# Two heads at a time in the last group of each attention of an eight-core Trainium2 kernel

## The chip, the cores and the metric

The kernel runs on the 8 cores of one Trainium2 chip, each core on one sample of the batch, with no exchange between cores. The metric is the device time of the slowest core in microseconds (us), the median of several executions. A core has five engines with queues of their own: PE (TensorE: products and transposes; PEld is its weight load), DVE (VectorE), ACT (ScalarE), POOL (GpSimd) and SP (SyncE, which here only asks for transfers). Each queue runs in order: an instruction that waits holds up all behind it.

## The reference

Eight layers, each as `x = x + layer(layernorm(x), ...)`, on `x` of 128 tokens by 512. Four of them matter here.

```python
x = x + _L1_xattn_ref(_layernorm(x), ctx_4096, Wq, bq, Wkv, bkv, Wo, bo)     # attention 0
x = x + _L1_ffn_ref(...); x = x + _L2_xattn_ref(...); x = x + _L2_ffn_ref(...)  # the experts part
x = x + _L3_xattn_ref(_layernorm(x), ctx_4096, Wq, Wk, Wv, Wd)               # attention 1
x = x + _L3_ffn_ref(_layernorm(x), w1, w2, w3)                               # last layer
```

Both attentions have 32 query heads in 8 groups of 4; a group shares one key and one value head of width 128. Per head: `softmax(q k^T * scale) v`, all heads then through the output weights. Attention 0 adds biases to q, k and v; attention 1 rotates q and k by position and masks what lies ahead. The last layer is `silu(x @ dq(w1).T) * (x @ dq(w2).T) @ dq(w3).T`, where `dq` first brings each weight to a 16-level code (NF4: blocks of 64, scaled by their largest magnitude, each element to the nearest of 16 levels, times that magnitude).

## The kernel before

Two strands of work share the engines. The **chain** is the eight layers, one after the other. The **codes** are the 16-level rounding of the last layer's weights, which depends on no layer and must be done when the last layer needs it: 17 tiles (15 of 128 x 1024 and two of 128 x 704). Per tile DVE finds the magnitude of each block (`scale_tile`, L1197 to L1201), POOL multiplies by its inverse (L503) and works out 4 of the 15 steps between levels (`rises`, L532 to L546), ACT takes the signs for the other 11 (`signs`, L923, and `first_signs`, L940), and DVE adds 10 of them up one by one (L1216, the "steps"), adds POOL's part (L1220) and multiplies by the magnitude (L1227). PE turns the result (`codes`, L572 and L776) and ACT copies it out of PSUM (`turned`, L950 and L956). A sign waits until the step six before it is done (a ring of six sign tiles); a turn waits for the copy of the one before.

Per group g of an attention, in the threads `attention(layer)` of the engines: PE forms the queries of the next group (bank 1 of PSUM) and the scores of this one (bank 0); DVE takes the row maxima (L1043); ACT takes the four exponentials with their row sums (L844); DVE inverts the sums (L1058); ACT scales the probabilities (L861, one instruction per head); PE turns them (into bank 3); ACT copies them (L856); PE multiplies by the values (again into bank 3); ACT copies the heads' output `oT` (L867 with the bias in attention 0, L869 in attention 1); PE multiplies by the output weights `o_ring`, four heads into bank 5 (`heads_out`: 8 matmul records, as each product of fp32 numbers leaves two). Groups overlap: turn and values product of group g come in the round of g+1, its output product in the round of g+2. In a last round (g = 8) group 7 goes through turn, values and output alone, and DVE then adds bank 5 to `x` (L1064).

The order on each queue is written out by hand: `in_turn(ORDER, ...)` takes from a string so many steps of each thread (`c` the chain, `s` the codes of that engine, on ACT `p` first signs, `t` copies of turns, `k` keys and values; on SP `k`, `q`, `o` are loads of keys-and-values, queries and output weights for the 16 groups of both attentions, two buffers each, `l` the experts' loads, `i` the first loads). No planner runs on the chip: these strings are the whole order, between engines only semaphores count. As far as they matter here, the strings of before give:

- ACT at the start: `bk` (waits for a small load), two loads of code tiles, the first sign, `spec` (L824, the copy that the first layer waits for).
- ACT in attention 0: 47 signs between the first queries' copy and the last `oT`; behind that `oT` two signs and a copy of a turn.
- DVE: the sum into `x` after attention 0 stands behind step 6 of tile 6 (counted from 0), the one after attention 1 behind step 5 of tile 14; at the very end the product by the magnitude (L1227) of the last tile, then the first half of the last sum, then the second.
- POOL: the sum that ends the rotation of group 7's queries stands behind the first two of 11 pieces of tile 13.
- SP: the output weights of group 2 stand behind the queries of group 6; the queries of groups 0 and 1 are asked for at the start.
- PE: three turns of code tiles between the output product of attention 1 and the last layer's normalised input.

Of the kernel before, what the change touches and what calls it, by code (L numbers as in the profile page):

```python
# [17 lines left out]
ACT = mybir.ActivationFunctionType  # L18
# [3 lines left out]
P = 128  # L22
# [3 lines left out]
N_KV = 8  # L26
# [110 lines left out]
N_RING = 2  # L137
# [44 lines left out]
def turned_before(n):  # L182
# [3 lines left out]


SYNC_ORDER = (
    "i12 k3 i1 q3 o2 i1 k5 i2 q1 k1 l2 q1 l1 q1 l2 i1 l2 i1 k1 l1 q1 k1 l1 o1 l2 q1 o1 l4 o1 l3 q1 l3 o1 l1 o1 k1 l4 q1 l2 o2 l1 k4 q1 o1 k1 q3 o2 q2 o2 q1 "
    "o3 "  # L190
)
TENSOR_ORDER = (
    "c3 w2 k2 c2 w1 c1 k2 c2 k1 c1 k1 c1 k1 c1 t1 c1 k1 t1 c2 k1 c1 t1 c4 t1 c1 t1 c3 t1 c7 t1 c3 t1 c2 k1 c3 t1 c7 t1 c3 t1 c1 k1 c1 t1 c3 k1 c1 t1 c1 k1 "
    "c1 t1 c4 k1 t1 c1 t1 c1 k1 c2 k1 t1 c2 t1 k1 c2 t1 c3 t1 c11 t1 c10 t1 c4 t1 c3 t1 c2 t1 c2 t3 c2 t1 c1 t1 c1 t2 c2 t2 c1 "
)
SCALAR_ORDER = (
# [5 lines left out]
)  # L202
VECTOR_ORDER = (
# [3 lines left out]
)  # L207
GPSIMD_ORDER = (
    "c1 n2 s9 n1 s6 c2 s3 c2 s2 n1 s4 c1 s9 n1 s9 n1 s11 n1 s13 n1 s12 n1 s5 k2 s1 c1 s5 n1 s1 c1 k1 s5 c2 s1 k1 c1 s2 c1 n1 s1 k1 s8 k1 s2 c1 n1 s1 k1 s3 "
    "c1 k1 s5 c1 n1 s2 c1 s8 c1 s2 n1 s3 c1 s3 k1 s3 c1 s2 n1 s3 c1 s2 c1 s9 n1 s9 n1 c1 s5 n1 s19 "  # L210
)


def program(nc, w, out):
    with ExitStack() as stack:
# [37 lines left out]
        def cutter():  # L253
# [51 lines left out]

        bk_scaled, b_scores, b_max, b_exp, b_prob, b_pT, b_pT_kept, b_q, b_qT, b_kv, b_kT, b_v, b_o, b_oT, b_rot, k_rot, s_mask_made, b_recip = sems(
            "bk_scaled scores row_max row_exp probs probs_turned probT_kept q_made qT_kept kv_made kT_kept v_kept heads_out oT_kept q_rotated k_rotated mask_made sums_recip")

        c_zero, c_wm, c_wm_kept, c_low, c_z, c_gate, c_hw, c_turn, c_hT, c_base, c_gy, c_g_kept, c_y_stats = sems(
            "wz_zero group_product group_product_kept low_rank gate_shifted gate_exp expert_h expert_turned expert_hT experts_out group_y group_g_kept group_stats")  # L310
# [16 lines left out]
        def scores(G):  # L327
            return bank(0)
# [10 lines left out]
        def o_w(G, h):  # L339
            return o_ring[:, G % N_RING, h * D:(h + 1) * D]  # L340
# [220 lines left out]
        def _(pe):  # L561
# [72 lines left out]
            def attention(layer):  # L634
                for g in range(-1, N_KV + 1):
                    G = N_KV * layer + g
                    slot = lambda i: group_slot(layer, g, i)

                    def heads_out(G):
                        pe.wait_ge(b_oT, G + 1)  # L640
                        pe.wait_ge(in_o[G % N_RING], 16 * (G // N_RING + 1))
                        for h in range(GROUP):
                            i = mm(bank(5), oT[:, h], o_w(G, h), G % N_KV == 0 and h == 0, G % N_KV == N_KV - 1 and h == GROUP - 1)
                        i.then_inc(o_used, 1)

# [24 lines left out]
                    if g >= 1:  # L670
# [9 lines left out]
                    if g >= 1:  # L680
# [4 lines left out]
                    if g == N_KV:  # L685
                        yield slot(7)
                        heads_out(G - 1)

            def keys_values():
                yield  # L690
# [115 lines left out]
        def _(act):  # L806
# [27 lines left out]
            def attention(layer):  # L834
                for g in range(-1, N_KV + 1):
                    G = N_KV * layer + g
                    slot = lambda i: group_slot(layer, g, i)
                    if 0 <= g < N_KV:
                        yield slot(0)
                        act.wait_ge(b_max, G + 1)  # L840
                        if G >= 2:
                            act.wait_ge(b_pT, G - 1)
                        for h in range(GROUP):
                            i = act.activation(prob[:, G % 2, h], scores(G)[:, chunk(h)], ACT.Exp, bias=negmax[:, h:h + 1], accum_out=sums[:, h:h + 1])  # L844
                        i.then_inc(b_exp, 1)
                    if layer == 0 and g + 1 < N_KV:
                        yield slot(2)
                        act.wait_ge(b_q, G + 2)
                        act.wait_ge(bk_scaled, 1)
                        for h in range(GROUP):  # L850
                            i = act.activation(qT[:, h], bank(1)[:, chunk(h)], ACT.Identity, bias=bq[:, GROUP * (g + 1) + h:GROUP * (g + 1) + h + 1])
                        i.then_inc(b_qT, 1)
                    if g >= 1:
# [3 lines left out]
                    if 0 <= g < N_KV:  # L857
# [112 lines left out]
        def _(dve):  # L970
# [65 lines left out]
            def attention(layer):  # L1036
                for g in range(-1, N_KV):
# [6 lines left out]
                    if layer == 1 and g + 1 < N_KV:  # L1044
# [10 lines left out]
                    if g >= 0:  # L1055
# [253 lines left out]
```

## Time and profile before

| | |
|---|---|
| time of the runs, median of 3 | 411.8 us (411.17 to 412.25) |
| time of the profiled execution | 413.23 us |
| span of its slowest core | 411.4 us (cores: 404.6 to 411.4) |
| PE busy | 331.3 us (81%) |
| DVE busy | 350.5 us (85%) |
| POOL busy | 314.9 us (77%) |
| ACT busy | 299.7 us (73%) |

The profile is one execution on the slowest core. The 1.8 us between time and span lie around the program. Busy shares are means over stages with different limits; the kernel's stages are the first two layers (to about 58 us), attention 0 (to 174), the experts part (to 241), attention 1 (to 361) and the last layer. In the rows that follow "idle before" names the instruction that ended the wait; a granted clock of 1.00 is 2.4 GHz, 0.50 is 1.2 GHz.

### The profile page before, as it was taken

How to read it: one execution, taken by the hardware profiler on the slowest of the kernel's cores; microseconds unless marked ns; L12 is line 12 of the kernel's file. 1: busy time of each engine (PE TensorE's matmuls, PEld its weight loads, DVE VectorE, ACT ScalarE, POOL GpSimd, SP SyncE). 2: the span in 40 equal slices, each digit the busy share in tenths (PEclk: the TensorE clock that was granted, in tenths of full speed). 3: DMA queues.
4: the chain of work that ended last, by engine and by line, in shares of the span. 5: the costliest groups of instructions: out<-in, count | busy, mean ns of one | idle time of the engine just before them, and what ended most of it. 6: DMA issues, size and time to landing. Idle time of an engine off the chain costs nothing.

```text
span 411.4 us, 5387 instructions; the slowest of 8 cores (404.6 to 411.4 us)
## 1 busy us (share of the span) xinstructions
PE 331.3 (81%) x1696; PEld 248.4 (60%) x1696; DVE 350.5 (85%) x473; ACT 299.7 (73%) x531; POOL 314.9 (77%) x248
## 2 busy tenths in 40 slices
PE   0768788787989998976617968787889998969996
PEld 0364578664768763543417847774676663359984
DVE  3289999999797789997889999999999998899882
ACT  1338559999899999944544868597889978886850
POOL 1928879998979998988543987699898459987970
PEclk9959899997888888867757778989978887767888
DMA  7992438997387574031110553334743434000000
GB/s 205 276 345 101 152 95 225 267 291 254 123 229 264 153 246 180 11 104 51 51 51 2 172 187 124 133 131 143 273 153 123 170 126 172 9 2 2 0 0 27
DMA packets 16796, 57.82 MB, mean 141 GB/s; under 512 B 4992, under 2 KB 6528, under 8 KB 12416
## 3 DMA queue, kind: packets, MB, share of 16 engines
q1 hardware_dynamic: 14320, 48.89, 36.7%
q10 hardware_dynamic: 2448, 8.59, 6.4%
q8 instruction: 14, 0.23, 0.3%
q14 instruction: 14, 0.11, 0.1%
HBM read 57.21 MB, written 0.26 MB: 140 GB/s over the span
## 4 chain that ended last, share of the span: by engine, by line
DVE 23%; PE 23%; ACT 10%; issue 8%; POOL 7%; DMA 3%; DVEq 1%; ACTq 0%; POOLq 0%; SPq 0%
PE ps L563 21%; DVE ps L1216 11%; ACT sign L923 5%; DMA o_ring<-in_o 3%; POOL pooled L546 3%; DVE u L1227 2%; DVE ps L1220 2%; PE ps L572 1%; DVE absmax L1197 1%; POOL slope L541 1%; POOL slope L532 1%; DVE rot_b L1054 1%; DVE rot_b L1053 1%; DVE xn L982 1%; ACT prob L844 1%
## 5 line engine op out<-in xcount | busy, mean ns | idle before, releaser
L1216 DVE SCALAR_TENSOR_TENSOR ps<-sign,ps 128x1024 f32<-128x1024 bf16 (+1 forms) x170 | 201.9, 1187 | 18.2 <-ACT sign L923 5.0
L923 ACT ACTIVATE sign<-v,shift 128x1024 bf16<-128x1024 f32 (+1 forms) x170 | 183.5, 1124 | 11.6 <-DVE ps L1216 8.4
L546 POOL TENSOR_TENSOR pooled<-pooled,slope 128x1024 f32<-128x1024 f32 (+1 forms) x51 | 116.2, 2278 | 3.2
L532 POOL TENSOR_SCALAR slope<-v 128x1024 f32<-128x1024 f32 (+1 forms) x68 | 69.8, 1026 | 6.3 <-POOL pooled L546 1.8
L563 PE MATMUL ps<-o_ring,oT 128*128 128x512 f32 x128 | 70.1, 699 | 2.0 <-DMA o_ring<-in_o 1.3
L563 PE MATMUL ps<-xnT,q_ring 128*128 128x128 f32 x512 | 68.8, 300 | 0.7 <-ACT xnT L816 0.7
L563 PEld LDWEIGHTS ps<-xnT,q_ring 128*128 128x128 f32 x512 | 67.5, 217 | 1.0 <-ACT xnT L816 1.0
L503 POOL TENSOR_TENSOR v<-v,inv 128x1024 f32<-128x1024 f32 (+1 forms) x17 | 31.6, 1857 | 37.5 <-DVE inv L1201 37.5
L541 POOL TENSOR_SCALAR slope<-slope 128x1024 f32<-128x1024 f32 (+1 forms) x51 | 51.7, 1013 | 3.0
L563 PEld LDWEIGHTS ps<-o_ring,oT 128*128 128x128 f32 x128 | 27.0, 222 | 32.5 <-issue 30.7
L563 PEld LDWEIGHTS ps<-ctxT,kv_ring 128*128 128x128 f32 x128 | 19.4, 227 | 13.4 <-issue 13.3
L563 PE MATMUL ps<-ctxT,kv_ring 128*128 128x128 f32 x128 | 20.8, 316 | 7.9 <-ACT w12T L880 6.1
L563 PE MATMUL ps<-xnT,w12T 128*128 128x128 f32 x176 | 26.4, 326 | 0.7 <-ACT xnT L816 0.7
L844 ACT ACTIVATE prob<-ps,negmax 128x128 f32<-128x128 f32 x64 | 22.7, 373 | 5.7 <-DVE negmax L1043 5.7
L563 PEld LDWEIGHTS ps<-xnT,w12T 128*128 128x128 f32 x176 | 26.0, 241 | 1.0 <-ACT xnT L816 1.0
L940 ACT ACTIVATE ps<-v,shift 128x1024 f32<-128x1024 f32 (+1 forms) x17 | 18.6, 1094 | 9.8 <-DVE u L1227 8.6
L861 ACT ACTIVATE prob<-prob,recip 128x128 f32<-128x128 f32 x64 | 20.7, 408 | 6.1 <-DVE recip L1058 4.4
L1220 DVE TENSOR_TENSOR ps<-ps,pooled 128x1024 f32<-128x1024 f32 (+1 forms) x17 | 20.3, 1193 | 2.6 <-DVE ps L1216 0.9
L1197 DVE TENSOR_REDUCE absmax<-v 128x16 f32<-128x1024 f32 (+1 forms) x17 | 20.0, 1176 | 1.4 <-DVE region L1227 0.4
L563 PE MATMUL ps<-kv_ring,ctxT 128*128 128x128 f32 x128 | 20.3, 312 | 0.0
L496 POOL TENSOR_TENSOR qT<-rot_a,rot_b 128x512 f32<-128x512 f32 x8 | 10.2, 1270 | 11.9 <-DVE rot_b L1054 11.8
L563 PEld LDWEIGHTS ps<-kv_ring,ctxT 128*128 128x128 f32 x128 | 19.1, 228 | 0.0
(178 smaller groups left out, 489.1 us busy)
## 6 DMA issues: line engine op xcount, KB each, us to landing
q_ring<-in_q SPq DMA_DIRECT2D x16, 1024.0 KB, 8.1
o_ring<-in_o SPq DMA_DIRECT2D x16, 1024.0 KB, 8.2
kv_ring<-in_kv SPq DMA_DIRECT2D x16, 512.0 KB, 5.2
v<-in_gates ACTq DMA_DIRECT2D x11, 512.0 KB, 6.6
v<-in_downs ACTq DMA_DIRECT2D x4, 512.0 KB, 5.6
region<-in_w SPq DMA_DIRECT2D x1, 1024.0 KB, 9.0
region<-in_wb SPq DMA_DIRECT2D x1, 1024.0 KB, 7.4
v<-in_downs ACTq DMA_DIRECT2D x2, 352.0 KB, 4.5
```

Source lines behind the costliest of these rows:

```text
L503: pool.tensor_tensor(blocks(tile_v(n)), blocks(tile_v(n)), across(inv, n), ALU.mult).then_inc(s_scaled, 1)
L532: pool.tensor_scalar(tile_slope(n, j % 2), v_n, factor * STEEP, -at * STEEP, ALU.mult, ALU.add).then_inc(s_pool_step, 1)
L541: pool.tensor_scalar(t if j else sum_n, t, low + rise, low, ALU.min, ALU.max).then_inc(s_pool_step, 1)
L546: pool.tensor_tensor(sum_n, sum_n, tile_slope(n, j % 2), ALU.add).then_inc(s_pooled if j == levels - 1 else s_pool_step, 1)
L563: return pe.matmul(o, l, r, start=first, stop=last)
L844: i = act.activation(prob[:, G % 2, h], scores(G)[:, chunk(h)], ACT.Exp, bias=negmax[:, h:h + 1], accum_out=sums[:, h:h + 1])
L861: i = act.activation(prob[:, G % 2, h], prob[:, G % 2, h], ACT.Copy, scale=recip[:, h:h + 1])
L923: act.activation(tile_sign(n, k), tile_v(n), ACT.Sign, bias=shift[:, SIGNED[k + 1]:SIGNED[k + 1] + 1], scale=shifts[SIGNED[k + 1]][0]).the ...
L940: act.activation(tile_sum(n), tile_v(n), ACT.Sign, bias=shift[:, k:k + 1], scale=shifts[k][0]).then_inc(s_first, 1)
L1197: dve.tensor_reduce(a, blocks(tile_v(n)), AX.X, ALU.max, apply_absolute_value=True)
L1216: dve.scalar_tensor_tensor(tile_sum(n), tile_sign(n, k), half_rise(SIGNED[k + 1]), tile_sum(n), ALU.mult, ALU.add).then_inc(s_step, 1)
L1220: dve.tensor_tensor(tile_sum(n), tile_sum(n), pooled_part(n), ALU.add).then_inc(s_added_pool, 1)
```

## The change

In the last group of both attentions (group 7), from the exponentials on, heads 0 and 1 go ahead of heads 2 and 3:

- ACT signals after the second of the four exponentials too; DVE inverts two sums and then the other two (one instruction becomes two); ACT scales two heads, signals, scales the other two.
- PE turns heads 0 and 1 into bank 1 (the queries' bank, free by then) and heads 2 and 3 into bank 0 (the scores' bank); before, all four went to bank 3 and waited for the `oT` copy of group 6. ACT copies each half.
- The values product is made twice with 256 columns, into bank 3 and bank 1; ACT copies `oT` in two halves; PE takes the output product of two heads after each.

New waits: DVE's first inversion for the early exponentials, and for the scaling of group 6; PE's turns, values and output halves each for their own half; ACT's copies likewise. New instructions per attention: one on DVE (inversion), two on ACT (two more, smaller copies), one product on PE (two records).

All five order strings are rewritten, over the whole kernel and not only around the two places. Read out as above, what is different:

- ACT at the start: two loads of code tiles, the first sign, the first of the `first_signs`, then `bk` and `spec`.
- ACT in attention 0: 49 signs and one more copy of a turn between the first queries' copy and the last half of `oT`; two of those signs and that copy stand between the two halves of `oT`.
- DVE: the sum into `x` after attention 0 stands behind step 5 of tile 6, that after attention 1 behind step 6 of tile 14; the conversion of the mask (L1071, L1072) moves from ahead of the last product of tile 2 to the middle of tile 3; at the very end the first half of the last sum stands ahead of the product by the magnitude of the last tile.
- POOL: the rotation sum of group 7 stands behind nine of the pieces of tile 13 (was two).
- SP: the output weights of group 2 stand ahead of the queries of group 5; the queries of group 0 behind the fifth, those of group 1 behind the seventh load of keys and values (each such load waits until the product two before is made).
- PE: one turn of a code tile in the values half-products, one in the output half-products, and one behind the turn of the last layer's input.

```diff
@@ TensorE, round g == N_KV
+pe.wait_ge(h_prob, layer + 1)
+turn(bank(1), lambda h: prob[:, (G - 1) % 2, h], 2).then_inc(h_pT, 1)
+pe.wait_ge(b_prob, G)
+turn(bank(0), lambda h: prob[:, (G - 1) % 2, 2 + h], 2).then_inc(b_pT, 1)
...
+pe.wait_ge(h_pT_kept, layer + 1)
+pe.wait_ge(b_oT, G - 1)
+mm(bank(3)[:, 0:2 * P], vv[layer][:, g - 1], first).then_inc(h_o, 1)
+pe.wait_ge(b_pT_kept, G)
+mm(bank(1)[:, 0:2 * P], vv[layer][:, g - 1], second).then_inc(b_o, 1)
+pe.wait_ge(h_oT, layer + 1)
+for h in (0, 1): mm(bank(5), oT[:, h], o_w(G - 1, h), False, False)
+pe.wait_ge(b_oT, G)
+mm(bank(5), oT[:, 2], o_w(G - 1, 2), False, False)
+mm(bank(5), oT[:, 3], o_w(G - 1, 3), False, True).then_inc(o_used, 1)
@@ ScalarE
+if g == N_KV - 1 and h == 1: i.then_inc(h_exp, 1)          # in the exponentials
+act.wait_ge(h_recip, layer + 1)                            # scale heads 0, 1 -> h_prob
+act.wait_ge(b_recip, G + 1)                                # scale heads 2, 3 -> b_prob
+act.copy(probT[:, 0:2], four(bank(1))[:, 0:2]).then_inc(h_pT_kept, 1)
+act.copy(probT[:, 2:4], four(bank(0))[:, 0:2]).then_inc(b_pT_kept, 1)
+act.copy(oT[:, 0:2], four(bank(3))[:, 0:2]).then_inc(h_oT, 1)   # with the bias in layer 0
+act.copy(oT[:, 2:4], four(bank(1))[:, 0:2]).then_inc(b_oT, 1)
@@ VectorE
+dve.wait_ge(h_exp, layer + 1); dve.wait_ge(b_prob, G)
+dve.reciprocal(recip[:, 0:2], sums[:, 0:2]).then_inc(h_recip, 1)
+dve.wait_ge(b_exp, G + 1)
+dve.reciprocal(recip[:, 2:4], sums[:, 2:4]).then_inc(b_recip, 1)
@@ the five order strings: all rewritten, for example the ends of VECTOR_ORDER
-... s15 c2 s1 c1 s12 c1 s6 c1 s3 c1 s9 c2
+... s16 c2 s1 c1 s11 c1 s7 c1 s3 c1 s7 c1 s1 c1
```

## Rows read from the trace of the kernel before

**Rows 1.** Busy us (x count) by stage and engine, granted clock, DMA
```profile
63.00:168.00 105.00, 94.22 (x500) 69.22 (x500) 90.66 (x98) 99.41 (x216) 95.57 (x67) 0.85 0.70 218
168.00:222.00 54.00, 34.59 (x143) 23.99 (x141) 46.89 (x84) 27.78 (x36) 34.17 (x32) 0.69 0.15 50
222.00:338.00 116.00, 98.62 (x574) 78.08 (x575) 109.47 (x137) 94.71 (x175) 91.50 (x72) 0.85 0.43 150
361.00:403.00 42.00, 38.14 (x232) 35.52 (x233) 37.71 (x41) 29.06 (x36) 32.61 (x28) 0.76 0.00 1
```

**Rows 2.** Waits of DVE, 63 to 168 us: total, times, longest
```profile
DVE ps L1216 <- ACT sign L923: 5.0, 6, 2.0
...
DVE u L1227 <- PE ps L572: 0.4, 1, 0.4
```

**Rows 3.** Waits of DVE, 168 to 222 us
```profile
DVE x L1128 <- PE ps L563: 1.0, 1, 1.0
...
DVE xn L982 <- POOL rstd L467: 0.2, 1, 0.2
```

**Rows 4.** Waits of DVE, 222 to 361 us
```profile
DVE x L1064 <- PE ps L563: 0.8, 1, 0.8
...
DVE absmax L1197 <- DVE region L1227: 0.4, 1, 0.4
```

**Rows 5.** Waits of ACT, 63 to 168 us
```profile
ACT qT L851 <- PE ps L563: 1.4, 1, 1.4
...
ACT prob L861 <- DVE recip L1058: 0.2, 1, 0.2
```

**Rows 6.** The chain that ended last, order of time: start, us, what
```profile
107.03 12.98 DMA o_ring<-in_o
```

**Rows 7.** Timeline of ACT: start, us, instruction, idle before and releaser
```profile
14.28 0.21 ACT L821 ACTIVATE bk<-bk 128x8 f32<-128x8 f32 x1 [11.82 <-DMA bo<-in_bo]
...
16.59 1.85 ACT L824 COPY region<-ps 128x2048 f32<-128x2048 f32 x1
...
167.28 0.69 ACT L867 ACTIVATE oT<-ps,bv 128x512 f32<-128x512 f32 x1
```

**Rows 8.** Timeline of DVE, three places
```profile
18.55 1.22 DVE L995 TENSOR_TENSOR region<-ps,region 128x1024 f32<-128x1024 f32 x1 [7.73 <-ACT region L824]
...
173.94 0.69 DVE L1064 TENSOR_TENSOR x<-ps,x 128x512 f32<-128x512 f32 x1
...
402.02 0.89 DVE L1227 SCALAR_TENSOR_TENSOR region<-ps,absmax 128x704 f32<-128x704 f32 x1
```

**Rows 9.** Timeline of PE, four places
```profile
66.70 3.74 PE L563 MATMUL ps<-xnT,q_ring 128*128 128x128 f32 x32
...
168.06 4.45 PE L563 MATMUL ps<-o_ring,oT 128*128 128x512 f32 x8
...
365.97 11.09 PE L563 MATMUL ps<-xnT,w12T 128*128 128x128 f32 x64 [0.68 <-ACT xnT L816]
...
403.01 1.11 PE L776 MATMUL ps<-ident,region 128*128 128x128 f32 x7 [0.28 <-issue]
```

**Rows 10.** Groups by line, shapes apart: busy us, mean ns, idle
```profile
L1216 DVE SCALAR_TENSOR_TENSOR ps<-sign,ps 128x1024 f32<-128x1024 bf16 x150 | 184.0, 1226 | 16.1 <-ACT sign L923 5.0 <-ACT ps L940 1.4
L923 ACT ACTIVATE sign<-v,shift 128x1024 bf16<-128x1024 f32 x150 | 167.0, 1156 | 11.2 <-DVE ps L1216 7.9 <-ACT sign L923 2.2 <-issue 1.0
...
L956 ACT COPY region<-ps 128x512 f32<-128x512 f32 x8 | 5.0, 624 | 9.0 <-PE ps L776 9.0
...
L1058 DVE RECIPROCAL recip<-sums 128x4 f32<-128x4 f32 x16 | 2.7, 171 | 1.6 <-ACT prob L844 1.6
...
L956 ACT COPY region<-ps 128x384 f32<-128x384 f32 x4 | 2.0, 504 | 0.6 <-PE ps L776 0.6
```

**Rows 11.** Busy time by stage, three us of the tail
```profile
366.00:369.00 3.00, 3.00 (x14) 3.00 (x15) 2.79 (x3) 3.00 (x4) 2.76 (x3) 0.50 0.00 0
```

**Rows 12.** DMA issues: queue, count, KB each, median us to landing
```profile
q_ring<-in_q SPq DMA_DIRECT2D x16, 1024.0 KB, 8.1
```

More of the change, by code:

```diff
@@ L188 @@
 SYNC_ORDER = (
-    "i12 k3 i1 q3 o2 i1 k5 i2 q1 k1 l2 q1 l1 q1 l2 i1 l2 i1 k1 l1 q1 k1 l1 o1 l2 q1 o1 l4 o1 l3 q1 l3 o1 l1 o1 k1 l4 q1 l2 o2 l1 k4 q1 o1 k1 q3 o2 q2 o2 q1 "
-    "o3 "
+    "i13 k5 o2 k1 i1 q2 k2 i1 q2 l2 k1 l1 q1 i1 q1 l1 k1 i1 l2 o1 l3 o1 l2 i1 l3 q1 l1 q1 l3 o1 l2 o1 k1 l3 q1 l4 o1 q1 l1 o1 l1 o1 k2 o1 q1 o1 k4 q4 o2 q2 "
+    "o4 "
 )
 TENSOR_ORDER = (
-    "c3 w2 k2 c2 w1 c1 k2 c2 k1 c1 k1 c1 k1 c1 t1 c1 k1 t1 c2 k1 c1 t1 c4 t1 c1 t1 c3 t1 c7 t1 c3 t1 c2 k1 c3 t1 c7 t1 c3 t1 c1 k1 c1 t1 c3 k1 c1 t1 c1 k1 "
-    "c1 t1 c4 k1 t1 c1 t1 c1 k1 c2 k1 t1 c2 t1 k1 c2 t1 c3 t1 c11 t1 c10 t1 c4 t1 c3 t1 c2 t1 c2 t3 c2 t1 c1 t1 c1 t2 c2 t2 c1 "
+    "c3 k3 c1 w3 c2 k2 c2 k1 c2 k1 t1 c2 t1 k1 c3 t1 c3 t1 k1 c2 t1 c7 t1 c2 t1 c4 t1 c2 k1 c3 t1 c8 t1 c3 t1 c2 t1 c1 k1 c4 k1 t2 c3 k1 c3 t1 c1 k1 t1 c2 "
+    "t1 k1 c1 t1 c1 k1 c2 k1 c4 t1 c5 t1 c12 t1 c3 t1 c5 t1 c2 t1 c1 t1 c5 t1 c2 t1 c2 t1 c1 t1 c1 t1 c1 t2 c2 t2 c1 "
 )
 SCALAR_ORDER = (
[5 rows of a table removed]
[5 rows of a table added]
 )
 VECTOR_ORDER = (
[3 rows of a table removed]
[3 rows of a table added]
 )
 GPSIMD_ORDER = (
-    "c1 n2 s9 n1 s6 c2 s3 c2 s2 n1 s4 c1 s9 n1 s9 n1 s11 n1 s13 n1 s12 n1 s5 k2 s1 c1 s5 n1 s1 c1 k1 s5 c2 s1 k1 c1 s2 c1 n1 s1 k1 s8 k1 s2 c1 n1 s1 k1 s3 "
-    "c1 k1 s5 c1 n1 s2 c1 s8 c1 s2 n1 s3 c1 s3 k1 s3 c1 s2 n1 s3 c1 s2 c1 s9 n1 s9 n1 c1 s5 n1 s19 "
+    "c1 n2 s12 n1 s2 c2 s5 c3 s2 n1 s12 n1 s7 n1 s14 n1 s11 n1 s13 n1 s7 c2 k2 s3 n1 s5 k1 s1 c2 k1 s3 c1 s1 c1 n1 s1 k1 s9 k1 c1 n1 s5 c1 k1 s6 c1 s2 n1 c1 "
+    "k1 s7 c1 s3 n1 s1 c1 s7 k1 s1 c1 s3 n1 c1 s10 c1 n1 s8 n1 s5 c1 s11 n1 s11 "
 )
@@ L669, in attention @@
                         i.then_inc(b_q, 1)
-                    if g >= 1:
+                    if g == N_KV:
+                        yield slot(2)
+                        pe.wait_ge(h_prob, layer + 1)
+                        turn(bank(1), lambda h: prob[:, (G - 1) % 2, h], 2).then_inc(h_pT, 1)
+                        yield slot(2.5)
+                        pe.wait_ge(b_prob, G)
+                        turn(bank(0), lambda h: prob[:, (G - 1) % 2, 2 + h], 2).then_inc(b_pT, 1)
+                    elif g >= 1:
                         yield slot(2)
@@ L679, in attention @@
                         heads_out(G - 2)
-                    if g >= 1:
+                    if g == N_KV:
+                        first, second = (probT[:, a:a + 2].rearrange("p h t -> p (h t)") for a in (0, 2))
+                        yield slot(5)
+                        pe.wait_ge(h_pT_kept, layer + 1)
+                        pe.wait_ge(b_oT, G - 1)
+                        pe.wait_ge(b_v, G)
+                        mm(bank(3)[:, 0:2 * P], vv[layer][:, g - 1], first).then_inc(h_o, 1)
+                        yield slot(5.5)
+                        pe.wait_ge(b_pT_kept, G)
+                        mm(bank(1)[:, 0:2 * P], vv[layer][:, g - 1], second).then_inc(b_o, 1)
+                        yield slot(7)
+                        pe.wait_ge(h_oT, layer + 1)
+                        pe.wait_ge(in_o[(G - 1) % N_RING], 16 * ((G - 1) // N_RING + 1))
+                        for h in (0, 1):
+                            mm(bank(5), oT[:, h], o_w(G - 1, h), False, False)
+                        yield slot(7.2)
+                        pe.wait_ge(b_oT, G)
+                        mm(bank(5), oT[:, 2], o_w(G - 1, 2), False, False)
+                        mm(bank(5), oT[:, 3], o_w(G - 1, 3), False, True).then_inc(o_used, 1)
+                    elif g >= 1:
                         yield slot(5)
@@ L844, in attention @@
                             i = act.activation(prob[:, G % 2, h], scores(G)[:, chunk(h)], ACT.Exp, bias=negmax[:, h:h + 1], accum_out=sums[:, h:h + 1])
+                            if g == N_KV - 1 and h == 1:
+                                i.then_inc(h_exp, 1)
                         i.then_inc(b_exp, 1)
@@ L852, in attention @@
                         i.then_inc(b_qT, 1)
+                    if g == N_KV:
+                        yield slot(3)
+                        act.wait_ge(h_pT, layer + 1)
+                        act.copy(probT[:, 0:2], four(bank(1))[:, 0:2]).then_inc(h_pT_kept, 1)
+                        yield slot(3.1)
+                        act.wait_ge(b_pT, G)
+                        act.copy(probT[:, 2:4], four(bank(0))[:, 0:2]).then_inc(b_pT_kept, 1)
+                        yield slot(6)
+                        act.wait_ge(h_o, layer + 1)
+                        if layer == 0:
+                            act.activation(oT[:, 0:2], four(bank(3))[:, 0:2], ACT.Identity, bias=bv[:, g - 1:g]).then_inc(h_oT, 1)
+                        else:
+                            act.copy(oT[:, 0:2], four(bank(3))[:, 0:2]).then_inc(h_oT, 1)
+                        yield slot(6.1)
+                        act.wait_ge(b_o, G)
+                        if layer == 0:
+                            act.activation(oT[:, 2:4], four(bank(1))[:, 0:2], ACT.Identity, bias=bv[:, g - 1:g]).then_inc(b_oT, 1)
+                        else:
+                            act.copy(oT[:, 2:4], four(bank(1))[:, 0:2]).then_inc(b_oT, 1)
+                        continue
                     if g >= 1:
@@ L856, in attention @@
                         act.copy(probT[:], four(bank(3))).then_inc(b_pT_kept, 1)
-                    if 0 <= g < N_KV:
+                    if g == N_KV - 1:
+                        yield slot(3.5)
+                        act.wait_ge(h_recip, layer + 1)
+                        for h in (0, 1):
+                            i = act.activation(prob[:, G % 2, h], prob[:, G % 2, h], ACT.Copy, scale=recip[:, h:h + 1])
+                        i.then_inc(h_prob, 1)
+                        yield slot(3.6)
+                        act.wait_ge(b_recip, G + 1)
+                        for h in (2, 3):
+                            i = act.activation(prob[:, G % 2, h], prob[:, G % 2, h], ACT.Copy, scale=recip[:, h:h + 1])
+                        i.then_inc(b_prob, 1)
+                    elif 0 <= g < N_KV:
                         yield slot(3.5)
@@ L1054, in attention @@
                         dve.tensor_tensor(rot_b[0:64], q[64:P], wide(sinT, 64, P), ALU.mult).then_inc(b_rot, 1)
-                    if g >= 0:
+                    if g == N_KV - 1:
+                        yield slot(3)
+                        dve.wait_ge(h_exp, layer + 1)
+                        dve.wait_ge(b_prob, G)
+                        dve.reciprocal(recip[:, 0:2], sums[:, 0:2]).then_inc(h_recip, 1)
+                        yield slot(3.1)
+                        dve.wait_ge(b_exp, G + 1)
+                        dve.reciprocal(recip[:, 2:4], sums[:, 2:4]).then_inc(b_recip, 1)
+                    elif g >= 0:
                         yield slot(3)
```

4 lines of the change are left out of this document (1 added, 3 removed), and 16 rows, old and new, of tables (SCALAR_ORDER, VECTOR_ORDER).

## The prediction, made before the changed kernel ran

> **What bounds the kernel now.** I read first the busy time by stage [rows 1], because an average over the program hides that the limit changes from stage to stage. From 222 to 338 us DVE is busy 109.47 of 116 us with 137 instructions; the other 6.5 us are 0.05 us between one instruction and the next. In attention 0 (63 to 168 us) it is ACT that is full, 99.41 of 105 us, while DVE has 90.66. In the last layer (361 to 403 us) DVE with 37.71 and PE with 38.14 of 42 us are level.
>
> Then the waits of DVE, stage by stage. In attention 0 they are six entries of together 9.4 us, and the largest, 5.0 us in six waits, is for ACT's signs [rows 2]: DVE waits since ACT is late. In the experts part they are six entries of 3.7 us [rows 3], the chain being short on work there. From 222 to 361 us they are three entries of 1.8 us, of which 0.8 us is the sum into `x` at the end of attention 1 waiting for PE [rows 4]. ACT itself waits 5.3 us in eight entries in attention 0 [rows 5]. The chain that ended last shows one cause: the output weights of group 2 are asked for at 107.03 us and take 12.98 us to land [rows 6], and a chain that is late there makes ACT, which runs in order, late with all behind it.
>
> So I count on DVE's clock. Its work hardly changes; the time changes by what its waits change, by what is moved past the two sums into `x`, and by who is last in the tail.
>
> **The change part by part**, each term in us and against the profiled execution (413.23, which is its span of 411.4 and 1.8 around it; the median of the runs is 1.4 below it).
>
> Start. The copy `spec` begins at 16.59, behind `bk`, which waited until 14.28 for a small load, two load issues and a sign [rows 7]; DVE waits 7.73 us for it, until 18.55 [rows 8]. Now loads and sign come ahead of `bk`, in time that ACT spent waiting (11.82 us), with one more sign. At best `spec` follows `bk` at once, at 14.5: -2.1. At worst the two signs end after `bk`'s load by their length of 1.16 [rows 10], which replaces nothing: +1.2. I take -1.0, as the wait in front of `bk` is long enough for loads and signs.
>
> Attention 0, ACT's work. Two more signs stand ahead of the last `oT`: 2 x 1.16 [rows 10]. One more copy of a turn: 0.6 [rows 10]. The halves: a copy of 384 columns takes 504 ns and one of 512 takes 624 [rows 10], so by the same line one of 256 takes 384, and two instead of one cost 0.14; two such pairs per attention, 0.3. Together +3.2, on the engine that is full. The Trainium skill ("ScalarE: Activation LUTs", section "What ACT_TABLE_LOAD costs") gives a fixed part for each activation and says that back-to-back ones overlap by some of it; by its figures a pair of copies costs 0.09 us more than one, and the 3.2 would be 3.1.
>
> Attention 0, ACT's waits. 5.3 us can be recovered at most, nothing at least. The load of group 2's output weights now stands ahead of a query load instead of behind a later one, the mask's conversion no longer stands between the last two products of tile 2, for whose turn PE waits; against that, other waits will come in a rewritten order. Between these ends I take half: -2.7.
>
> End of attention 0. The last `oT` ends at 167.28 + 0.69 = 167.97 [rows 7]; PE's eight records last from 168.06 to 172.51 [rows 9]; the sum into `x` begins at 173.94 [rows 8], 1.4 us after PE, since step 6 of tile 6 is in front of it on DVE. From the last `oT` to the sum it is 6.0 us. With halves only four records (2.2 us) stand behind the second `oT`; with a handover of some 0.4 us and that step gone it is 2.6: -3.4. If DVE is again late by a step, -2.2. The step has to be done after the sum instead: 1.23 and a gap [rows 10], +1.3. The values product in two halves passes as many columns as before: nothing, under cover of PE's other work in that stage. PE's turns no longer wait for the `oT` of group 6; their cover is the output product behind them.
>
> The experts part has 3.7 us of waits on DVE [rows 3], and the step moved behind the sum can fill some: -0.4, between -1.3 (the whole step) and 0.
>
> Attention 1. DVE is the limit, so a shorter end of the chain is worth only the 0.8 us for which the sum waits [rows 4]; and one more step stands ahead of it, 1.3: +0.5. The inversions, 0.17 each with a gap [rows 10], add 0.2 per attention: +0.4. POOL's rotation sum of group 7 stands seven pieces later on a queue that is not full; I cost it at nothing, and if POOL comes late with it, the scores of group 7 wait and all of the chain behind them. The wait of DVE's inversion for the scaling of group 6 is met by ACT's order (scaling stands ahead of the exponentials). ACT's wait for the half inversion has two more scalings, the `oT` of group 6 and the signs queued behind it, and DVE's steps wait for those signs.
>
> Tail. DVE ends the last tile at 402.02 + 0.89 = 402.91, and PE's last turn, which needs it, waited 0.28 us at 403.01 [rows 8, 9]. With one step fewer after the sum DVE comes 1.3 us sooner, less some 0.4 for the first half of the last sum, now in front of the product. Then PE is the last alone, and only its 0.28 us are gained: -0.3.
>
> Sum: -1.0 + 3.2 - 2.7 - 3.4 + 1.3 - 0.4 + 0.5 + 0.4 - 0.3 = -2.4. From 413.2 that is 410.8; from the median of 411.8 it is 409.4.
>
> **The rivals.** Within 0.3% (1.2 us) of 411.8 this kernel's measurement can't be told from no change: 410.6 to 413.0.
>
> *ACT's waits stay.* The rewritten order brings as many waits as it removes, and ACT's 3.2 us eat what the halves give. For: ACT has only 5.6 us free of 105 [rows 1]. Against: the late load [rows 6] is a wait that the new order has no reason to keep. The sum without its -2.7 is +0.3: 412.1.
>
> *A query load that comes late: slower.* The queries of groups 0 and 1 were asked for at the start; now group 1's stand on SP behind the seventh load of keys and values, which waits for the fifth product of keys. Group 1's query product ran at 66.70 [rows 9], and a query load takes 8.1 us to land [rows 12]: asked for later than 58.6, or 57.6 with the start's 1.0, it delays the first groups one for one, while DVE's queue stands behind the row maxima. Should it take the 12.98 us of the load in [rows 6], that is 4.9 us: 414.3; it is slower by more than the bound from a delay of 3.6 us. For: each load in front of it waits for PE. Against: PE's new order puts the fifth keys ahead of the second turned input.
>
> *The clock in the tail.* The first batch of the last layer takes 11.09 us for 64 records [rows 9], and in its first three us the granted clock is 0.50 (1.2 GHz) with 14 records [rows 11], after four short waits and only turns on PE. The change takes two of the three turns out of that gap. All 64 records at that pace would take 13.7 us, 2.6 more, and PE is the last in the tail: 409.4 + 2.6 = 412.0. The Trainium skill ("TensorE: Matmul & The Clock Gate", section "Why this matters for your kernels") warns that idle gaps between bursts of matmuls bring PE back to the lower level; by that rule a barer gap speaks against the change.
>
> *A larger gain.* All of ACT's 5.3 us and the step's 1.3 in the experts part come: 409.4 - 2.6 - 0.9 = 405.9.
>
> **How the numbers follow.** The forecast of 409.4 with its own range of 406.5 to 410.5: 0.44. The larger gain: 0.08. ACT's waits stay: 0.20 (0.17 within the bound, 0.03 slower). The late query load: 0.20 (0.17 slower, 0.03 within). The clock: 0.08 (0.05 within, 0.03 slower). Faster is 0.44 + 0.08 = 0.52, the same 0.17 + 0.03 + 0.05 = 0.25, slower 0.03 + 0.17 + 0.03 = 0.23. All terms at their good ends give 404.8, at their bad ends 416.2; leaving out some 1 in 10 on either side I give 405.5 to 414.5.
>
> **What would show it.** In the changed profile: `spec` begins before 16; the waits of ACT in attention 0 below 3 us and DVE's for signs below 4; output weights of group 2 landing before PE asks; four records, not eight, between the second `oT` and the sum after attention 0; DVE still without waits from 222 us on; in the tail PE without a wait for the last tile. Wrong it would be if the first groups of attention 0 start later than now, if ACT's two signs between the `oT` halves wait for DVE, or if DVE gets waits in attention 1.

## The result and the profile after

The changed kernel takes 414.63 us (median of 20 runs, 411.08 to 419.53) where the kernel before takes 411.18 us (20 runs): ratio 1.0078, 95% interval [1.0059, 1.0097]. It is slower by some 3.2 us, where 409.4 us and a gain were forecast, and it lies just past the upper end of the range (414.5).

The profiled execution of the changed kernel took 411.08 us, its fastest, and that of the kernel before 413.23, above all its timed runs. So the two pages alone would have the sign wrong. Busy time by stage of the slowest core after, to be held against [rows 1, 11] (columns as there):

```profile
63.00:168.00 105.00, 98.05 (x506) 72.89 (x506) 93.77 (x99) 101.64 (x218) 94.16 (x66) 0.82 0.71 218
168.00:222.00 54.00, 33.19 (x166) 23.88 (x164) 49.27 (x91) 30.09 (x38) 36.12 (x34) 0.67 0.35 108
222.00:338.00 116.00, 96.58 (x556) 74.22 (x557) 107.78 (x131) 91.10 (x178) 94.61 (x75) 0.89 0.45 130
361.00:403.00 42.00, 38.19 (x236) 35.65 (x237) 35.73 (x37) 27.00 (x34) 28.54 (x24) 0.76 0.01 4
366.00:369.00 3.00, 3.00 (x19) 3.00 (x19) 2.87 (x3) 1.78 (x2) 2.84 (x3) 0.61 0.00 0
```

In attention 0 three engines are fuller: ACT 101.64 of 105 (was 99.41), PE 98.05 (was 94.22), DVE 93.77 (was 90.66); POOL is not (94.16, was 95.57). The waits there answer to [rows 5] and [rows 2]; ACT's are 3.3 us in six entries, the longest and the last being (total, times, longest):

```profile
ACT prob L871 <- ACT sign L983: 0.9, 2, 0.5
ACT prob L921 <- DVE recip L1126: 0.7, 1, 0.7
...
ACT oT L927 <- PE ps L566: 0.3, 1, 0.3
```

DVE's are 5.5 us in four entries, where they were 9.4. PE's scores are now the longest single entry; the two kinds of ACT's signs are together 3.0 us, where they were 6.4 (5.0 [rows 2] and 1.4):

```profile
DVE negmax L1103 <- PE ps L566: 2.0, 2, 1.1
DVE ps L1284 <- ACT ps L1000: 1.6, 1, 1.6
DVE ps L1284 <- ACT sign L983: 1.4, 2, 1.3
```

The places of [rows 7, 8, 9] in the timelines after; first ACT:

```profile
14.72 1.87 ACT L851 COPY region<-ps 128x2048 f32<-128x2048 f32 x1 [0.85 <-PE ps L566]
...
163.77 0.48 ACT L892 ACTIVATE oT<-ps,bv 128x256 f32<-128x256 f32 x1
164.29 0.58 ACT L1010 COPY w12T<-ps 128x512 f32<-128x512 f32 x1
164.77 2.19 ACT L983 ACTIVATE sign<-v,shift 128x1024 bf16<-128x1024 f32 x2
166.86 0.46 ACT L898 ACTIVATE oT<-ps,bv 128x256 f32<-128x256 f32 x1
```

DVE, at the start and at the end of attention 0:

```profile
16.70 1.23 DVE L1055 TENSOR_TENSOR region<-ps,region 128x1024 f32<-128x1024 f32 x1 [6.25 <-ACT region L851]
...
161.22 1.17 DVE L1267 TENSOR_SCALAR inv<-absmax 128x16 f32<-128x16 f32 x1
...
163.50 7.90 DVE L1284 SCALAR_TENSOR_TENSOR ps<-sign,ps 128x1024 f32<-128x1024 bf16 x6
171.49 0.69 DVE L1132 TENSOR_TENSOR x<-ps,x 128x512 f32<-128x512 f32 x1
```

PE, group 1's queries, the last output product and the last layer's first batch:

```profile
65.39 3.74 PE L566 MATMUL ps<-xnT,q_ring 128*128 128x128 f32 x32
...
167.38 2.39 PE L566 MATMUL ps<-o_ring,oT 128*128 128x512 f32 x4
...
364.95 9.92 PE L566 MATMUL ps<-xnT,w12T 128*128 128x128 f32 x64
```

What the forecast wanted to see is mostly there: `spec` begins at 14.72, four records stand behind the second `oT`, PE asks for no late output weights (none of PE's waits in that stretch is for a load), DVE's waits for signs are below 4 us. ACT's waits went from 5.3 to 3.3 us, not below 3. And one sign of being wrong is there: from 222 to 361 us DVE waits 2.4 us, all of it for PE in attention 1, where it waited 1.8 in all before.

```profile
DVE rot_a L1112 <- PE ps L566: 2.4, 2, 1.9
```

At the end of attention 0 PE is through at 167.38 + 2.39 = 169.77, but the sum starts at 171.49, behind six rises of DVE (7.90 us).

These are single cores of one execution. The means over the eight cores of an execution say more; they are worked out from the timelines, for both kernels, for the changed one profiled a second time, and for the two experiments that take it apart (below). Waits are DVE's idle times as the profile lists them; its work is the rest, with the short gaps between instructions and any waiting inside them:

| us, mean over 8 cores | before | halves | orders | after | after again |
|---|---|---|---|---|---|
| last copy of `oT` of attention 0 ends | 165.73 | 165.63 | | 167.10 | 166.77 |
| sum behind attention 0 starts | 171.71 | 171.40 | 173.75 | 171.46 | 171.28 |
| from it to the sum behind attention 1 | 185.36 | 185.91 | 188.23 | 187.34 | 187.52 |
| of this work / waits | 180.63 / 4.74 | 181.12 / 4.79 | 183.60 / 4.63 | 184.14 / 3.21 | 184.08 / 3.43 |
| from there to the last addition | 48.31 | 47.65 | 47.64 | 46.85 | 46.90 |
| last addition starts | 405.38 | 404.96 | 409.63 | 405.65 | 405.69 |
| mean granted clock of the cores | 0.831 | 0.863 | 0.885 | 0.885 | 0.883 |

The sum behind attention 0 comes 0.25 and 0.43 us earlier, not 3.9, and the stretch behind it is 2.0 to 2.2 us longer. The tail is shorter by 1.4 us, but part of that is the clock: over the 32 core spans of before, halves and the two profiles of after, a span falls by 27 us (plus or minus 23) per unit of granted clock and the tail alone by 15 (plus or minus 7). At one clock the changed kernel's spans are longer by 1.5 us (plus or minus 1.5): +0.35 from the end of the first two layers to the first sum, +2.0 between the sums, -0.55 in the tail, and -0.3 (plus or minus 1.3) in the start.

### The profile page after: what moved, and what is told of

It reads as the page before. It is cut to its first block and busy times, and to the rows that moved or that the text cites. A ratio compares the mean times of both kernels' runs of the same rounds, so it can differ in the third digit from the quotient of the medians.

```text
span 409.3 us, 5401 instructions; the slowest of 8 cores (406.4 to 409.3 us)
## 1 busy us (share of the span) xinstructions
PE 327.6 (80%) x1700; PEld 245.9 (60%) x1700; DVE 356.5 (87%) x475; ACT 298.7 (73%) x535; POOL 313.6 (77%) x248
## 5 line engine op out<-in xcount | busy, mean ns | idle before, releaser
L983 ACT ACTIVATE sign<-v,shift 128x1024 bf16<-128x1024 f32 (+1 forms) x170 | 181.9, 1119 | 12.7 <-DVE ps L1284 10.8
L566 PE MATMUL ps<-o_ring,oT 128*128 128x512 f32 x128 | 68.6, 683 | 0.0
L566 PE MATMUL ps<-xnT,w12T 128*128 128x128 f32 x176 | 25.2, 317 | 0.0
L566 PEld LDWEIGHTS ps<-xnT,w12T 128*128 128x128 f32 x176 | 24.8, 232 | 0.5 <-ACT xnT L843 0.5
L575 PE MATMUL ps<-ident,xn 128*128 128x128 f32 x24 | 5.4, 366 | 22.0 <-DVE xn L1042 22.0
L566 PE MATMUL ps<-ctxT,kv_ring 128*128 128x128 f32 x128 | 19.9, 306 | 3.8 <-issue 2.4
L921 ACT ACTIVATE prob<-prob,recip 128x128 f32<-128x128 f32 x56 | 17.9, 398 | 5.7 <-DVE recip L1126 5.7
L575 PE MATMUL ps<-ident,u 128*128 128x128 f32 x88 | 16.2, 318 | 6.9 <-ACT w12T L1010 6.9
L575 PEld LDWEIGHTS ps<-ident,u 128*128 128x128 f32 x88 | 12.6, 164 | 12.2 <-issue 12.0
```

What stands on the lines that cost most here:

```text
L566: return pe.matmul(o, l, r, start=first, stop=last)
L575: i = pe.transpose(o[:, chunk(c)], src(c), ident[:])
L983: act.activation(tile_sign(n, k), tile_v(n), ACT.Sign, bias=shift[:, SIGNED[k + 1]:SIGNED[k + 1] + 1], scale=shifts[SIGNED[k + 1]][0]).the ...
```

## The experiments

Steps are named by engine and piece; `st6.5` is the sixth rise of tile 6. Each kernel ran against the kernel before on the same chip.

**Halves or orders?**

```diff
 halves: the changed code, the order strings of before
-TENSOR  ... T_t4.1 turn7 O6 pv7 T_t5.0 O7
+TENSOR  ... T_t4.1 turn7 turn7b O6 pv7 pv7b T_t5.0 O7 O7b
 orders: the code of before, the new order strings (each pair of half steps
 one step, at the place of the second)
```

halves: 

> The halves alone: the order strings of before, with the step of each second half put right behind its first half. Port theory (DVE's small limit on the magnitudes, 128x16 in SBUF, waits for the POOL instruction that runs, and the new order strings meet longer ones): the strings are those of before, so the 17 limits stay near 4.5 us in all and the ratio to before is 0.997 to 1.002. Rival (the halves themselves cost: four more copies and four more waits on full queues): 1.005 to 1.010.

orders: 

> The order strings of the changed kernel alone, without the halves: each pair of steps is one step again, at the place of the second. Port theory: the 17 limits take some 8 us, as in the changed kernel, and the ratio to before is 1.005 to 1.010. Rival (the halves cost): 0.997 to 1.002.

Measured: halves 411.23 us, ratio 0.9999 [0.9976, 1.0021]; orders 418.58 us, 1.0171 [1.0131, 1.0211]. The halves alone do nothing, and the rewritten orders alone cost 7 us. Together they cost 3.2: so in the new orders, which were made for them, the halves give back some 4 us, 2.3 to 2.5 of them at the first sum (173.75 against 171.46 and 171.28 in the table). Under the lists of before PE is through at 169.96 on one core of halves and the sum starts at 171.41, behind six rises of DVE. From halves to the changed kernel nothing differs but the lists, so the whole loss is the lists'.

**Waits inside an instruction.** DVE's small maximum L1199 (L1267 after) takes 0.17 us at its shortest, and in the changed kernel up to 1.6. Its group before (15 of 128x16; busy us, mean ns, idle before):

```profile
L1199 DVE TENSOR_SCALAR inv<-absmax 128x16 f32<-128x16 f32 x15 | 3.8, 250 | 1.2
```

And after:

```profile
L1267 DVE TENSOR_SCALAR inv<-absmax 128x16 f32<-128x16 f32 x15 | 7.5, 501 | 1.1
```

The mean doubled. The trace shows what the long ones wait for: each ends right behind an instruction of POOL that was running when it began. The longest, in two timelines of the same core:

```profile
79.07 1.63 DVE L1267 TENSOR_SCALAR inv<-absmax 128x16 f32<-128x16 f32 x1
...
78.33 2.35 POOL L549 TENSOR_TENSOR pooled<-pooled,slope 128x1024 f32<-128x1024 f32 x1
```

All 47 that take over 0.25 us on the eight cores end 0.03 to 0.04 us behind the end of such an instruction, as do all 30 in the kernel before. In both kernels I replaced it by a reduction over pairs (magnitude, floor):

```diff
-dve.tensor_scalar(i, a, 1.2e-38, None, ALU.max)
+dve.tensor_reduce(i, absmax[:, n % 2, 0:i.shape[1]], AX.X, ALU.max)   # pairs
```

floor_before: 

> The kernel before, with the limit on the magnitudes taken as a maximum over pairs (magnitude, constant) by a reduction, an operation of the same size, in place of the operation with a constant. Port theory: the reduction doesn't wait for POOL, the 17 take 2.9 us instead of 4.5, and the ratio to before is 0.995 to 0.999. Rival (the lengthening of the limits is hidden): 1.000.

floor_after: 

> The changed kernel with the same edit. Port theory: the 17 limits fall from 8.3 us to 2.9, and the ratio to before falls from 1.008 to 0.995 to 1.000. Rival (the loss is from steps moved ahead of the sum after attention 1, or from the halves): it stays at 1.006 to 1.010.

Measured: floor_before 413.20 us, 1.0027 [1.0003, 1.0051]; floor_after 413.82 us, 1.0059 [1.0034, 1.0084]. The long ones are gone (group of floor_after):

```profile
L1269 DVE TENSOR_REDUCE inv<-absmax 128x16 f32<-128x32 f32 x15 | 2.8, 185 | 1.1
```

But the time stays. In floor_after DVE's work is 370.87 us against 376.18 (mean over cores, to the last addition), and its waits are 34.54 against 29.47: what the instruction no longer waits for, DVE waits for elsewhere, 3.4 us of it in attention 0, for ACT and PE. So the changed kernel does not get its loss back when these waits go. That they have no share in the loss is not shown: the two kernels with the reduction lie only 0.6 us apart, as the kernel before became slower by it.

**Where in the program?** The new orders in one stretch, those of before in the others, all with the halves:

```diff
 new_first:   new | sum of attention 0 | before
 new_middle:  before | sum of attention 0 | new | sum of attention 1 | before
 new_last:    before | sum of attention 1 | new
```

new_first: 

> Has the halves of both last groups, the changed kernel's orders on all five engines up to the sum behind attention 0, and from there the order of before for all that is left (each second half right behind its first). Theory 1, the loss lies between the two sums (the profiled executions took 185.4 us from one sum to the other before and 187.4 after): ratio to before 0.997 to 1.001, no loss. Theory 2, it lies in attention 0, where the query weights are loaded later: 1.005 to 1.008. Theory 3, it is spread over the three stretches: 1.002 to 1.003.

new_middle: 

> Has the halves, the order of before up to the sum behind attention 0, the changed kernel's from there up to the sum behind attention 1, and that of before for the rest. Theory 1, the loss lies between the two sums: ratio to before 1.005 to 1.009 (2.0 us of the milestones and more). Theory 2, it lies in attention 0: 0.998 to 1.001. Theory 3, it is spread: 1.002 to 1.003.

new_last: 

> Has the halves, the order of before up to the sum behind attention 1, and the changed kernel's from there (VectorE's sum of the first 512 outputs before the last codes, ScalarE's and TensorE's steps of the tail). Theories 1 and 2: ratio to before 0.998 to 1.001. Theory 3, the loss is spread: 1.002 to 1.003. If the tail alone loses what the whole change loses, all three fall: 1.006 to 1.009.

Measured: 414.48 us, 1.0063 [1.0034, 1.0091]; 415.94 us, 1.0089 [1.0062, 1.0116]; 414.11 us, 1.0066 [1.0043, 1.0088]. All theories fall: each third costs as much as the whole. The traces of new_last and new_middle show why this can't locate anything. Where one list goes over into the other, steps come in a sequence that neither had. DVE's waits near the second sum in new_last, on its slowest core:

```profile
DVE ps L1275 <- ACT sign L974: 3.1, 1, 3.1
```

There ACT's copy of a turn, early in the new list, stands ahead of the sign that DVE needs, and PE's turn for it, late in the old list, is behind the output product. On the mean of the cores DVE waits 2.7 us, and the sum is 2 us later than in halves. In new_middle, DVE waits for PE at the second sum:

```profile
DVE x L1123 <- PE ps L557: 3.2, 1, 3.2
```

**The control, the loads and the place of the second sum.**

```diff
 after_again: the changed kernel, unaltered
 late_q:   halves, with the new order on SP alone
 early_q:  the changed kernel, with SP's order of before
 sum_back: the changed kernel
-VECTOR  ... st14.5 st14.6 sum stats7 st14.7 xn7
+VECTOR  ... st14.5 sum stats7 st14.6 xn7 st14.7
```

after_again: 

> The changed kernel once more, unaltered. Theory A, the loss is in the stretches and the one profiled execution only hid it: ratio to before 1.006 to 1.010, and a second profile that is longer than the first (mean start of the last sum over the cores at 407 us or later, where the first had 405.65), the excess in VectorE's waits. Theory B, the first measurement was off: 1.000 to 1.003, and the second profile is like the first.

late_q: 

> Has the halves and the order of before on every engine but SP, whose order of transfers is the changed kernel's (query weights of groups 0 and 1 behind keys, values and output weights). Theory Q, the late query load carries the loss: ratio to before 1.005 to 1.009. Theory L, the loss lies in the engines' lists of steps: 0.998 to 1.002.

early_q: 

> The changed kernel with the order of transfers of before on SP. Theory Q: the loss goes, ratio to before 0.998 to 1.002. Theory L: it stays, 1.005 to 1.010.

sum_back: 

> The changed kernel with the sum behind attention 1 (with its statistics, and the normalisation one step behind) put back before the seventh rise of tile 14, where before has it. Theory R, the two rises that VectorE now does between the two sums are the loss and a sum that comes earlier is worth its 1.3 us: ratio to before 1.003 to 1.006, 0.3% below the changed kernel on this chip. Theory W, VectorE has to do that rise anyway before the last codes and the tail only shifts: no difference to the changed kernel, 1.006 to 1.010.

Measured: after_again 413.86 us, 1.0084 [1.0052, 1.0115]; late_q 417.87, 1.0177 [1.0137, 1.0218]; early_q 412.73, 1.0059 [1.0034, 1.0085]; sum_back 413.25, 1.0074 [1.0046, 1.0102].

The loss repeats; the second profile is like the first to 0.3 us in every stretch, so theory A was right on the time and wrong on the profile. late_q reads as if theory Q held, but its profile names another load (DVE's waits, 60 to 130 us):

```profile
DVE ident_bf L1130 <- DMA mask<-in_mask: 8.2, 1, 8.2
```

The mask, late in SP's new order, meets DVE's old list, which wants it early; the first row maximum of group 1 is at 73.53 us there, against 74.33 in halves. early_q says the same from the other side: most of the loss stays without the late loads. sum_back moves one rise across the sum: the stretch before it gets 1.6 us shorter (185.91), the tail 1.7 longer (48.56). Theory W: DVE has to do that rise anyway.

**What sets the end of attention 0?**

```diff
 sum_early: the changed kernel
-VECTOR  ... st6.2 st6.3 st6.4 st6.5 sum stats3 st6.6 xn3
+VECTOR  ... st6.2 st6.3 sum stats3 st6.4 st6.5 xn3 st6.6
 prob_four, prob_all (before), prob_after (changed): groups of attention 0
-act.activation(prob[:, G % 2, h], prob[:, G % 2, h], ACT.Copy, scale=recip[:, h:h + 1])
+dve.tensor_tensor(prob[:, G % 2], prob[:, G % 2], recip over 128 columns, ALU.mult)
 turn_before, turn_after: groups 2 to 5 of attention 0
-act.copy(probT[:], four(bank(3)))
+dve.tensor_reduce(probT, bank(3) as single elements, AX.X, ALU.max)
```

sum_early: 

> The changed kernel with the sum behind attention 0 two rises of VectorE earlier (behind the fourth rise of tile 6, not the sixth; the normalisation one rise earlier). In the profile of the changed kernel the last output product ends some 2.3 us before the sum starts. Theory S, a sum that comes earlier ends the kernel earlier: the sum starts 2 us earlier and the ratio to before falls from 1.008 to 1.002 to 1.005. Theory W, VectorE's list sets the end from there on: the sum starts 2 us earlier, the stretch between the sums takes 2 us more, and the ratio stays at 1.006 to 1.010.

prob_four: 

> The kernel before, in which VectorE multiplies the probabilities of the groups 0, 2, 4 and 6 of attention 0 by the reciprocals of their sums (one instruction behind the reciprocal) in place of ScalarE (four of 0.17 us). ScalarE loses 2.7 us of the 100 that it works from the first scores to the sum, VectorE, idle for 7.8 us in attention 0, gets some 2.8 more. Theory A, ScalarE sets the length of attention 0: the sum comes 1.5 to 2.7 us earlier, ratio to before 0.993 to 0.997. Theory V, VectorE's work from attention 0 on sets the end, and its waits there are not free: 1.000 to 1.007.

prob_all: 

> The same with all eight groups of attention 0: ScalarE loses 5.4 us, VectorE gets 5.6. Theory A: the sum 2 to 4 us earlier, as far as VectorE's waits reach, ratio 0.990 to 0.997. Theory V: 1.002 to 1.014.

prob_after: 

> The changed kernel with the probabilities of the groups 0, 2, 4 and 6 of attention 0 normalised on VectorE. Theory A: 1.5 to 2.7 us below the changed kernel, ratio to before 1.001 to 1.005. Theory V: at or above the changed kernel, 1.007 to 1.015.

turn_before: 

> The kernel before, in which the turned probabilities of the groups 2 to 5 of attention 0 are copied out of their bank by VectorE (one reduction over single elements each, in places where VectorE waits now) and not by ScalarE. Unlike the multiplication it has one operand, from a bank, so that it should take 0.7 us each time. ScalarE loses 4 x 0.6 = 2.4 us, VectorE gets 2.8 us into its 7.8 us of waits. Theory A, ScalarE sets the length of attention 0: the sum comes 1 to 2.4 us earlier, ratio to before 0.994 to 0.998. Theory V, VectorE's work sets it as much: 1.000 to 1.005.

turn_after: 

> The same four copies on VectorE in the changed kernel. Theory A: the ratio to before falls from 1.008 to 1.002 to 1.006. Theory V: 1.007 to 1.013.

| | us | ratio to before | 95% interval |
|---|---|---|---|
| sum_early | 415.36 | 1.0084 | [1.0053, 1.0115] |
| prob_four | 414.22 | 1.0058 | [1.0034, 1.0083] |
| prob_all | 417.43 | 1.0139 | [1.0103, 1.0175] |
| prob_after | 418.75 | 1.0185 | [1.0136, 1.0235] |
| turn_before | 412.44 | 1.0032 | [1.0009, 1.0054] |
| turn_after | 414.40 | 1.0066 | [1.0040, 1.0093] |

sum_early: with two rises fewer ahead of it the sum starts at 171.0 us, only 0.3 to 0.5 earlier, since now DVE waits for PE there; on the slowest core:

```profile
DVE x L1130 <- PE ps L564: 0.9, 1, 0.9
```

The last `oT` ends at 168.24, 1.1 to 1.5 later than in the changed kernel, and 2.8 us lie between it and the sum, close to what the forecast had (2.6). The stretch behind takes 2.3 to 2.5 us more (189.81) and the time is no shorter than that of the changed kernel. The sum cannot come at 168 because `oT` is not there.

The multiplications spoil their own test. DVE needed not 0.7 but 1.68 us for each; in prob_four, on the slowest core:

```profile
L1064 DVE TENSOR_TENSOR prob<-prob,recip 128x512 f32<-128x512 f32 x4 | 6.7, 1684 | 0.4
```

6.7 us came upon DVE instead of 2.8; its waits in attention 0 took 5.4 of them (7.84 to 2.47), the rest made attention 0 longer by 1.3, and ACT, relieved, waited for DVE instead:

```profile
ACT prob L846 <- DVE negmax L1046: 6.1, 3, 2.7
```

turn_before is the clean test. Its reductions take what was meant (three of them in one group, one in another):

```profile
L1059 DVE TENSOR_REDUCE probT<-ps 128x512 f32<-128x512 f32 x3 | 2.0, 666 | 0.0
```

ACT is busy 2.1 us less in the stretch from the first row maximum to the sum; its idle time there rises from 4.1 to 5.6 us, and the stretch gets 0.6 shorter (103.7 against 104.25); in turn_after it stays (105.7). So theory A falls: ACT does not set the length alone. In 14 of the 19 profiled executions (all but orders, late_q and the three with the multiplication) it is 119.05 to 119.95 us from the end of the first two layers to the sum, whatever was rewritten. Neither less work on DVE (floor_after) nor less on ACT (turn_before) shortens it by more than 0.6 us. What holds it there is not shown. I found no version that beats the kernel before.

## Why the prediction was wrong, step by step

Mean over the cores, from the same timelines, unless a row is named.

- **Start, -1.0.** `spec` is earlier by 1.87 us on the cores shown (16.59 [rows 7], 14.72), but among the cores of the kernel before alone it lies between 14.2 and 16.6. On the mean, DVE's first work behind it is 0.1 to 0.25 us earlier, and the end of the first two layers 0.35 to 0.5. At most half came, and that is within the spread.
- **Attention 0, ACT's work, +3.2.** From the end of the first two layers to the last `oT` ACT is busy 105.75 and 105.47 us in place of 105.05: +0.7 and +0.4. The term was too large: I counted the two signs and the copy from the first queries' copy on, but up to the first row maximum the new list has two signs and one copy less. So the work moved back: behind the first row maximum it is 98.3 and 98.0 us in place of 94.2, ahead of it 7.5 in place of 10.8. The half copies take 0.36 and 0.37 us, a whole one 0.60: 0.13 more for a pair, where 0.14 was worked out (the two halves of `oT` with the bias take 0.30 more than a whole).
- **Attention 0, ACT's waits, -2.7. This step failed.** From the end of the first two layers to the last `oT` ACT is idle 9.8 and 9.6 us in place of 8.6: +1.2 and +1.0. Behind the first row maximum its idle time did fall, from 4.1 to 3.1 us. But in the 14 to 15 us ahead of it, it rose from 4.5 to 6.7 and 6.5, nearly all for PE. The wait was moved ahead of the stretch that I looked at, not recovered. I had read ACT's waits from 63 us on [rows 5], and a window that begins in the middle of a wait shows no such thing.
- **End of attention 0, -3.4. This step failed too.** From the last `oT` to the sum it is 4.4 and 4.5 us in place of 6.0: -1.6 and -1.5, where I had -2.2 for DVE late by a step, and DVE was late, with six rises in front of the sum. And the last `oT` itself comes 1.4 and 1.0 us later, where the terms above made it 0.5 us earlier. The place is the last group: its row maximum stands 99.5 and 99.1 us behind the end of the first two layers, where it stood 99.1, but from it to the last `oT` it is 16.0 us in place of 14.6. ACT is idle for 0.4 us there in both kernels, so each step more counts in full, and the new list has one sign and two copies of a turn more in that place. What the halves give behind the last `oT`, the steps around them take ahead of it. So the sum moves by -0.25 and -0.43 and not by -3.9.
- **Step behind the sum, experts and attention 1, +1.3 - 0.4 + 0.5 + 0.4 = +1.8.** Measured 2.0 to 2.2 between the sums: two rises more on DVE (2.6 us), longer waits inside instructions, which were not in the forecast, and 1.3 to 1.5 us fewer waits. The total of that step held. The rise was to be paid for by an earlier sum, and is paid without one.
- **Tail, -0.3.** -0.55 at one clock.
- **The rivals.** The late query load gave the time (414.3) by the wrong way: group 1's queries are asked for at 54.08 us, ahead of the 57.6 that the rival needs, their product runs at 65.39 us, not later than 66.70 [rows 9], and early_q keeps most of the loss. Group 1's row maximum does come 2.7 us later (77.3 against 74.6 on the mean), group 0's 1.7 earlier; it is the same in early_q, so it is the lists and not the load. The clock in the tail gave no loss either: the first batch takes 9.92 us, not 11.09 [rows 9]. PE stands idle for 4.89 us ahead of it, and the granted clock is 0.50 (1.2 GHz) from 361 to 368 us, which agrees with the rule of the Trainium skill that I cited against the change ("TensorE: Matmul & The Clock Gate", section "Why this matters for your kernels"). But before, the batch ran at 0.50 for its first 6.1 us and now for 3.0, so the barer gap cost the batch nothing. "ACT's waits stay" is the nearest in mechanism, at 412.1.

```profile
54.08 8.72 SPq L398 DMA_DIRECT2D q_ring<-in_q  x2
...
363.16 1.11 PE L575 MATMUL ps<-ident,xn 128*128 128x128 f32 x4 [4.89 <-DVE xn L1042]
```

With the measured sizes the sum is -0.4 up to the sum behind attention 0, +2.1, -0.55: +1.2 us. The traces at one clock give +1.5 (plus or minus 1.5), the timed runs +3.2 to +3.5. The profiled executions (411.08 and 412.92) lie below the medians of 414.63 and 413.86. The spans of all cores, which every timed run has, say more: on the chip of after_again their mean is 408.83 us in 7 runs of the changed kernel and 405.75 in 14 of the kernel before, at granted clocks of 0.885 and 0.900, and at one clock the changed kernel's are longer by 2.3 us (plus or minus 0.7). So the cores are slower on the mean, not only the slowest; some 0.7 us goes with the lower clock of those runs, and about 1 us of the loss is not located in any stage. What is shown is that the rewritten lists carry the loss and the halves none of it, and that neither the query load nor the place of a sum is the cause.

## What to carry to other kernels

When two engines that feed each other are both nearly full in a stage (here ACT with 95% and DVE with 86% of attention 0), a wait that one of them loses can come back as a wait of the other, as in floor_after and turn_before: cost the end of the stage from both, and book a gain only where both get less to do. A static order for five engines is one piece: the same halves are worth 4 us under one set of lists and nothing under another, and a foreign third of a list costs as much as the whole. Count what a new list puts into a stretch from an event that both kernels have, or work that only moved is costed as new. And before comparing two profiles, compare each with the median of its own runs, take means over the cores, and look at the clock.

## What was not expected of the hardware

A multiplication of 128x512 numbers on DVE, both operands in SBUF, took 0.69 to 2.64 us on the slowest core of prob_four (1.68 on average) while POOL was 90% busy, and a maximum over 128x16 took 0.17 to 1.63; a reduction over pairs took 0.18 to 0.19 in all 17 places. The Trainium skill ("SBUF — State Buffer", section "Who interferes with whom") says that DVE and GpSimd share a second pair of ports, which whoever starts first keeps for the whole instruction; that two operands in SBUF, or a fast mode of `tensor_scalar`, need it, and that `tensor_reduce` on trn2 does not. The traces agree with it: the long maxima end 0.03 to 0.04 us behind the instruction of POOL that ran when they began, and all 98 long multiplications of the three kernels that have them end 0.53 to 0.55 us behind one. That the maximum ran in a fast mode is not shown. The trace shows such a wait as a longer instruction and not as idle time: it stands in no list of waits.
